# Two reorderings at the start of the attention stage: POOL's powers and DVE's residual rows

## The chip, the cores and the metric

The kernel runs on all 8 cores of one Trainium2 chip, each on its own four sequences, with no exchange between cores. The metric is the device time of the slowest core in microseconds (us). Each core has TensorE (PE), VectorE (DVE), ScalarE (ACT), GpSimd (POOL) and SyncE (SP). Each engine works through its own list of instructions in order, and semaphores order the lists against each other.

## The reference

32 sequences of 256 token ids. Three layers follow each other, all in float32:

```
h = token_tower(x)                      # embedding + MLP, 3 message rounds over 8-token chunks,
                                        # combined = local + bc;  logits = layernorm(combined) @ head_w
h = h + attention(layernorm(h))         # 8 heads of 8, chunks of 128 tokens, decay mask exp(-s*diff),
                                        # out = o @ w_proj + b_proj
h = h + ffn(layernorm(h))               # shared MLP + 8 experts, top 2 by softmax(x @ Wr)
```

where `layernorm(x) = (x - mean) / sqrt(var + 1e-5)`. What matters here is how the first line hands over to the second: the final layernorm of the tower gives h (64 numbers for each token), and the layernorm in front of the attention needs the mean and the variance of each row of h.

## The kernel before

A core holds 1024 tokens, in two halves (h = 0 and 1) of 512. A half is four tiles c2 = 0 to 3 of 128 tokens by 64 numbers, taken in pairs: pair 0 is tiles 0 and 1, pair 1 is tiles 2 and 3. The order on every engine is written out by hand.

Around the change the work of each half is this chain:

1. ACT squares the tower's rows (`a_squares`), whose sums land in `ve_f0` and `ve_f1`.
2. POOL raises them to the power -1/2, one `power` per pair: `rstd_f0`, `rstd_f1` (the final powers).
3. DVE makes the residual rows, `a_hidden(h, g)`: `h_res` from PSUM, `rstd_f` and `hb`, two instructions per pair.
4. DVE takes the rows' statistics: `a_sums` (two BATCH_NORM_STATS2), `stats_merge` (two BATCH_NORM_AGGREGATE), `stats_eps` (one TENSOR_SCALAR into `ve_a0` or `ve_a1`).
5. POOL raises these to the power -1/2: `rstd_a0`, `rstd_a1` (the attention powers).
6. `xn = (h_res - mean) * rstd_a`. Of half 0 DVE makes it (`normalize`), of half 1 POOL does, right behind each of its attention powers.
7. PE transposes `xn`, ACT copies the transpose in float16 to the upper partitions of `xs1` (`a_high`), and DVE writes what float16 left over to the lower partitions, 64 to 127 (`a_low`, L1158). Half 0 is done in two parts, half 1 in one.
8. PE multiplies `xs1` by the query, key and value weights (`b_queries_keys`, `b_values`). ACT copies the results (`qk_hi`) and DVE splits them (`b_split`, L1165): of half 0 the first split stands ahead of `stats_eps("a1", PAIRS[1])`, the other two behind it.
9. PE forms the scores of half 0 (`b_scores(0, n)`, n = 0 to 7, in eight tiles), which wait for all three splits. DVE masks the tiles 0, 2, 3, 4, 6 and 7 (`b_mask`, L1197), POOL masks 1 and 5 (`mask`, L1444), and PE multiplies them with the values (`b_outputs`). Everything after that (projection, residual, feed-forward) follows on PE.

PE has filler matmuls on a tile of zeros, `keep_warm`: 13 ahead of the transposes of half 0, 5 behind them, and 4 ahead of the first scores.

Of the kernel before, what the change touches and what calls it, by code (L numbers as in the profile page):

```python
# [40 lines left out]
HALVES = 2  # L41
# [60 lines left out]
def build(nc, ids, words, small, consts, towerw, attnw, w1, w2, out):  # L102
    with ExitStack() as ctx:
# [133 lines left out]
        def s(name):  # L237
            if name not in SEMS:
                SEMS[name] = ctx.enter_context(nc.semaphore(name))
            return SEMS[name]  # L240
# [24 lines left out]
        def row_bank(h, pair):  # L265
            return 2 * h + pair
# [16 lines left out]
        def token_order(x, part):  # L283

            return x.rearrange("p (m k i) -> p k m i", m=NN, i=RUN)[:, 2 * part[0]:2 * (part[-1] + 1)]

        def transposed(bank, h, part):
            return PS[0:D, bank(h, part[0]), columns(part)].rearrange("p (k m i) -> p k m i", m=NN, i=RUN)
# [711 lines left out]
        def _(dve):  # L1000
# [13 lines left out]
            def stats_sums(key, x, cols=range(C2)):  # L1014
                for k in cols:
                    ch.step(v.bn_stats(st[key][:, k, :], x[k]))
                marks[key, cols[0]] = ch.k

            def stats_merge(key, cols=range(C2)):
                ch.settle(marks[key, cols[0]])  # L1020
                for k in cols:
                    ch.step(v.bn_aggr(mv[key][:, k, :], st[key][:, k, :]))
                marks[key, cols[0]] = ch.k

            def stats_eps(key, cols=range(C2)):
                ch.settle(marks[key, cols[0]])
                k = slice(cols[0], cols[-1] + 1)
                v.tensor_scalar(ve[key][:, k], mv[key][:, k, 1], EPS, None, ALU.add).then_inc(s("stats_" + key), 1)  # L1028

            PAIRS = range(0, 2), range(2, 4)  # L1030
# [102 lines left out]
            def rows(h):  # L1133
                return [h_res[:, h, c2, :] for c2 in range(C2)]

            def a_hidden(h, g):
                key = f"f{h}"
                dve.wait_ge(s("small_read"), 4)
                dve.wait_ge(s("rstd_" + key), g + 1)
                for c2 in PAIRS[g]:  # L1140
                    c0 = (c2 % 2) * TAB + DT
                    v.scalar_tensor_tensor(h_res[:, h, c2, :], PS[:, row_bank(h, g), c0:c0 + D], rstd[key][:, c2:c2 + 1],
                                           hb[:, :], ALU.mult, ALU.add).then_inc(s("a_h"), 1)

            def a_sums(h, g):
                dve.wait_ge(s("a_h"), C2 * h + 2 * g + 2)
                stats_sums(f"a{h}", rows(h), PAIRS[g])

            def normalize(h, key, x, cols=range(C2)):
                dve.wait_ge(s(f"rstd_{key}{h}"), 2 if cols[0] else 1)  # L1150
                for c2 in cols:
                    v.tensor_scalar(x[:, h, c2, :], h_res[:, h, c2, :], mv[f"{key}{h}"][:, c2, 0:1],
                                    rstd[f"{key}{h}"][:, c2:c2 + 1], ALU.subtract, ALU.mult).then_inc(s(f"{key}_xn"), 1)

            def a_low(h, k=0):
                part = PARTS[h][k]
                dve.wait_ge(s("xs1_hi"), 2 * h + k + 1)
                tt(token_order(xs1[D:P, h, :], part), transposed(t1_bank, h, part), token_order(xs1[0:D, h, :], part),  # L1158
                   ALU.subtract).then_inc(s("xs1_lo"), 1)
# [156 lines left out]
            stats_eps("a0", PAIRS[0])  # L1316
            stats_merge("a0", PAIRS[1])
            stats_eps("a0", PAIRS[1])
            a_hidden(1, 0)
            normalize(0, "a", xn, PAIRS[0])  # L1320
            normalize(0, "a", xn, PAIRS[1])
            a_sums(1, 0)
            a_low(0, 0)
            stats_merge("a1", PAIRS[0])
            a_low(0, 1)
            stats_eps("a1", PAIRS[0])
            a_hidden(1, 1)
            a_sums(1, 1)
# [56 lines left out]
        def _(pool):  # L1385
# [10 lines left out]
            def power(key, count, cols):  # L1396
                pool.wait_ge(s("stats_" + key), count)
                g.tensor_tensor(rstd[key][:, cols], ve[key][:, cols], minus_half[:, cols], ALU.pow  # L1398
                                ).then_inc(s("rstd_" + key), 1)

            PAIRS = slice(0, 2), slice(2, 4)
# [57 lines left out]
                g.tensor_tensor(yacc[:, h, :], yacc[:, h, :], yraw(pr) if h == 0 else ytmp[:, pr % 2, :], ALU.add  # L1459
                                ).then_inc(s("y_sum"), 1)  # L1460

            for h in range(HALVES):
                for k in range(2):
                    power(f"f{h}", 2 * (k + 1), PAIRS[k])
            for k in range(2):
                power("a0", k + 1, PAIRS[k])

            for k in range(2):
                power("a1", k + 1, PAIRS[k])
# [146 lines left out]
```

## Time and profile before

| | |
|---|---|
| runs, us | 119.98, 120.29, 118.93 (median 119.98) |
| profiled execution | 120.21 us, span of its slowest core (core 5) 118.7 |
| spans of cores 0 to 7 | 117.7, 116.8, 116.0, 115.7, 117.1, 118.7, 117.2, 116.1 |
| mean granted clock of cores 0 to 7 | 0.986, 0.985, 1.000, 1.000, 0.985, 0.986, 0.985, 1.000 |
| PE busy | 106.6 us (90%) |
| DVE busy | 67.2 us (57%) |
| ACT busy | 66.2 us (56%) |
| POOL busy | 41.2 us (35%) |
| chain that ended last | PE 67%, DVE 10%, issue 7%, POOL 5% |

The profile is of one execution. All times of the rows below count from the span's start on the slowest core, core 5, unless a row says otherwise. A timeline row gives start, length, engine, line and instruction, and in brackets how long the engine had been idle and what it waited for. Where it merges several instructions (x2, x4), the length runs from the start of the first to the end of the last. A DVE instruction can start while the one before it is still writing, so starts can lie closer together than lengths.

### The profile page before, as it was taken

How to read it: one execution, taken by the hardware profiler on the slowest of the kernel's cores; microseconds unless marked ns; L12 is line 12 of the kernel's file. 1: busy time of each engine (PE TensorE's matmuls, PEld its weight loads, DVE VectorE, ACT ScalarE, POOL GpSimd, SP SyncE). 2: the span in 40 equal slices, each digit the busy share in tenths (PEclk: the TensorE clock that was granted, in tenths of full speed). 3: DMA queues.
4: the chain of work that ended last, by engine and by line, in shares of the span. 5: the costliest groups of instructions: out<-in, count | busy, mean ns of one | idle time of the engine just before them, and what ended most of it. 6: DMA issues, size and time to landing. Idle time of an engine off the chain costs nothing.

```text
span 118.7 us, 2806 instructions; the slowest of 8 cores (115.7 to 118.7 us)
## 1 busy us (share of the span) xinstructions
PE 106.6 (90%) x841; PEld 59.7 (50%) x841; DVE 67.2 (57%) x204; ACT 66.2 (56%) x160; POOL 41.2 (35%) x56
## 2 busy tenths in 40 slices
PE   3689997999899898999994999997999999899992
PEld 1177997779687643445552452543344232243371
DVE  1471522053255539899857479961865599365341
ACT  5099647549463593485175577415677756457500
POOL 7351521030110167388504004700480298007500
PEclk9999999999999999999999599999999999999999
DMA  1993019993000000000000000000000000000011
GB/s 28 263 270 139 0 8 240 210 182 101 0 6 0 0 0 0 6 3 3 6 3 0 0 0 6 0 0 0 6 3 0 0 0 0 6 0 3 0 44 44
DMA packets 1774, 4.68 MB, mean 39 GB/s; under 512 B 224, under 2 KB 736, under 8 KB 1632
## 3 DMA queue, kind: packets, MB, share of 16 engines
q1 hardware_dynamic: 1760, 4.51, 15.2%
q8 instruction: 7, 0.11, 0.4%
q14 instruction: 7, 0.06, 0.2%
HBM read 4.24 MB, written 0.26 MB: 38 GB/s over the span
## 4 chain that ended last, share of the span: by engine, by line
PE 67%; DVE 10%; issue 7%; POOL 5%; ACT 4%; DMA 4%; DVEq 0%; SPq 0%; ACTq 0%; POOLq 0%
PE PS L364 63%; DMA sm<-in_small 4%; POOL rstd_f L1398 2%; ACT hT L799 2%; DVE mtok L1261 1%; DVE rw L1258 1%; PE PS L638 1%; ACT square L799 1%; POOL rstd_a L1398 1%; DVE rw L1256 1%; POOL rstd_u L1398 1%; PE PS L526 1%; PE PS L509 1%; DVE rmax L1252 1%; POOL rstd_c L1398 1%
## 5 line engine op out<-in xcount | busy, mean ns | idle before, releaser
L799 ACT ACTIVATE gring<-PS,sm 128x512 f32<-128x512 f32 x36 | 22.9, 682 | 12.8 <-PE PS L364 12.8
L364 PE MATMUL PS<-gring,w_sb 128*64 128x512 f32 x72 | 19.4, 616 | 0.5 <-DVE yacc L1284 0.5
L364 PE MATMUL PS<-idle 128*128 128x128 f16 (+2 forms) x111 | 17.6, 304 | 1.9 <-DVE idle L1036 1.9
L364 PE MATMUL PS<-xs,w_hi 128*128 128x512 f16 x36 | 14.3, 396 | 0.0
L364 PE MATMUL PS<-xs,w_lo 128*128 128x512 f16 x36 | 14.1, 393 | 0.0
L364 PEld LDWEIGHTS PS<-idle 128*128 128x128 f16 x111 | 9.2, 105 | 7.2 <-issue 4.4
L364 PEld LDWEIGHTS PS<-xs,w_hi 128*128 128x128 f16 x36 | 3.5, 98 | 12.2 <-issue 9.9
L1197 DVE TENSOR_TENSOR probs<-PS,decay 128x512 f32<-128x512 f32 x12 | 7.7, 680 | 2.1 <-PE PS L364 2.1
L1444 POOL TENSOR_TENSOR probs<-probs,decay 128x512 f32<-128x512 f32 x4 | 5.1, 1271 | 9.9 <-ACT probs L799 9.8
L1398 POOL TENSOR_TENSOR rstd_c<-ve_c,minus_half 128x2 f32<-128x2 f32 x4 | 2.8, 706 | 12.0 <-DVE ve_c L1028 12.0
L1459 POOL TENSOR_TENSOR yacc<-yacc,ytmp 128x512 f32<-128x512 f32 x3 | 3.8, 1269 | 8.4 <-DVE ytmp L1293 8.4
L1398 POOL TENSOR_TENSOR rstd_u<-ve_u,minus_half 128x1 f32<-128x1 f32 x3 | 1.7, 554 | 14.3 <-ACT square L799 14.3
L364 PEld LDWEIGHTS PS<-gring,w_sb 128*64 128x64 f32 x72 | 3.7, 134 | 4.2 <-issue 3.1
L799 ACT ACTIVATE square<-PS,eps_col 128x128 f32<-128x128 f32 x11 | 3.9, 375 | 2.7 <-PE PS L364 2.5
L799 ACT ACTIVATE qk_hi<-PS 128x512 f16<-128x512 f32 x8 | 4.2, 599 | 2.1 <-PE PS L364 2.0
L364 PE MATMUL PS<-probs,vx 128*32 128x128 f32 x128 | 5.4, 279 | 0.0
L799 ACT ACTIVATE xs<-PS 64x256 f16<-64x256 f32 (+1 forms) x6 | 2.7, 446 | 4.5 <-PE PS L638 2.3
L1110 DVE TENSOR_TENSOR pre<-PS,a_sb 128x128 f32<-128x128 f32 x12 | 2.7, 283 | 4.3 <-ACT a_sb L799 4.3
L799 ACT ACTIVATE o<-PS 64x256 f32<-64x256 f32 x4 | 1.5, 378 | 6.3 <-PE PS L364 6.3
L1272 DVE COPY mb<-PS 128x512 f32<-128x512 f32 x4 | 2.7, 689 | 4.0 <-PE PS L364 4.0
L364 PEld LDWEIGHTS PS<-xs,w_lo 128*128 128x128 f16 x36 | 3.6, 99 | 2.1
L364 PE MATMUL PS<-pre,w2u 128*128 128x128 f32 (+4 forms) x30 | 4.5, 290 | 0.0
(203 smaller groups left out, 231.2 us busy)
## 6 DMA issues: line engine op xcount, KB each, us to landing
w_raw<-in_w SPq DMA_DIRECT2D x2, 576.0 KB, 9.7
tw<-in_towerw SPq DMA_DIRECT2D x1, 608.0 KB, 7.0
w_sb<-in_w SPq DMA_DIRECT2D x1, 576.0 KB, 11.7
wa<-in_attnw SPq DMA_DIRECT2D x1, 388.0 KB, 6.4
words_sb<-in_words SPq DMA_DIRECT2D x1, 320.0 KB, 3.5
tw<-in_towerw SPq DMA_DIRECT2D x1, 320.0 KB, 6.5
cst<-in_consts SPq DMA_DIRECT2D x1, 272.0 KB, 7.1
ids_sb<-in_ids SPq DMA_DIRECT2D x2, 128.0 KB, 5.6
```

The costliest lines, as they stand in the source:

```text
L364: return nc.tensor.matmul(o, lhsT, rhs, start=start, stop=stop, skip_group_check=True)
L509: nc.tensor.transpose(PS[:, B_TRN, 0:NCHUNK], rtok[:, :], ident).then_inc(s("t_T"), 1)
L526: i = nc.tensor.transpose(PS[0:D, t1_bank(h, c2), c2 * P:(c2 + 1) * P], xn[:, h, c2, :], ident)
L638: i = nc.tensor.transpose(PS[0:D, t2_bank(h, c2), c2 * P:(c2 + 1) * P], xn2[:, h, c2, :], ident)
L799: return nc.scalar.activation(o, i, f, **kw)
L1110: tt(pre[:, d, :], PS[:, B_NBR, N0 - d:N0 - d + NCHUNK], a_sb[:, :], ALU.add).then_inc(s("t_pre"), 1)
L1197: tt(probs[:, b, j, :].rearrange("p (a g c) -> p a g c", a=2, g=2), PS[:, score_bank(h, n), :].rearrange("p (a g c) -> p a g c", a=2, g=2) ...
L1252: ch.step(v.tensor_scalar(rmax[:, h, 3, :], rmax[:, h, 2, :], 1.0, None, ALU.add))
L1272: v.tensor_copy(mb[:, h, pr, :], PS[:, weight_bank(h, pr), :]).then_inc(s(f"m_loaded{h}{pr}"), 1)
L1398: g.tensor_tensor(rstd[key][:, cols], ve[key][:, cols], minus_half[:, cols], ALU.pow).then_inc(s("rstd_" + key), 1)
L1444: g.tensor_tensor(p, p, decay[:, 2 * j:2 * j + 2, :].rearrange("p (o g) c -> p o g c", o=1) .broadcast_to([P, 2, 2, CH]), ALU.mult).then_i ...
L1459: g.tensor_tensor(yacc[:, h, :], yacc[:, h, :], yraw(pr) if h == 0 else ytmp[:, pr % 2, :], ALU.add).then_inc(s("y_sum"), 1)
```

## The change

DVE: `a_hidden(1, 0)`, the residual rows of half 1's first pair, moves from ahead of half 0's normalising to behind it, and also behind the first `a_low`. Both `a_low` of half 0 now stand ahead of `a_sums(1, 0)` and `stats_merge("a1", PAIRS[0])`. POOL: half 0's attention powers move ahead of half 1's final powers. No instruction is added, removed or resized, and the lists of PE, ACT and SP are the same.

```diff
             stats_merge("a0", PAIRS[1])
             stats_eps("a0", PAIRS[1])
-            a_hidden(1, 0)
             normalize(0, "a", xn, PAIRS[0])
             normalize(0, "a", xn, PAIRS[1])
+            a_low(0, 0)
+            a_hidden(1, 0)
+            a_low(0, 1)
             a_sums(1, 0)
-            a_low(0, 0)
             stats_merge("a1", PAIRS[0])
-            a_low(0, 1)
             stats_eps("a1", PAIRS[0])
             a_hidden(1, 1)
...
-            for h in range(HALVES):
-                for k in range(2):
-                    power(f"f{h}", 2 * (k + 1), PAIRS[k])
+            for k in range(2):
+                power("f0", 2 * (k + 1), PAIRS[k])
             for k in range(2):
                 power("a0", k + 1, PAIRS[k])
+            for k in range(2):
+                power("f1", 2 * (k + 1), PAIRS[k])
```

On DVE, from the last statistics of half 0 on (`xn` is the normalised half 0, `xs` at L1158 is `a_low`, `h_res` is `a_hidden` of half 1):

```order
 L1028 TENSOR_SCALAR ve_a<-mv_a 128x2
+L1152 TENSOR_SCALAR xn<-h_res,mv_a,rstd_a 128x64 x4
+L1158 TENSOR_TENSOR xs<-PS,xs 64x4x4x16
 L1142 SCALAR_TENSOR_TENSOR h_res<-PS,rstd_f,hb 128x64 x2
-L1152 TENSOR_SCALAR xn<-h_res,mv_a,rstd_a 128x64 x4
+L1158 TENSOR_TENSOR xs<-PS,xs 64x4x4x16
 L1016 BN_STATS st_a<-h_res 128x6 x2
-L1158 TENSOR_TENSOR xs<-PS,xs 64x4x4x16
 L1022 BN_AGGR mv_a<-st_a 128x2 x2
-L1158 TENSOR_TENSOR xs<-PS,xs 64x4x4x16
 L1028 TENSOR_SCALAR ve_a<-mv_a 128x2
```

The pair of `h_res` now stands between the two `a_low`, and the statistics of half 1's first pair start behind both.

On POOL, from the last power of the message rounds on (`rstd_f` are final powers, `rstd_a` attention powers, `xn` the normalised half 1):

```order
 L1398 TENSOR_TENSOR rstd_u<-ve_u,minus_half 128x1
-L1398 TENSOR_TENSOR rstd_f<-ve_f,minus_half 128x2 x4
-L1398 TENSOR_TENSOR rstd_a<-ve_a,minus_half 128x2 x3
-L1473 TENSOR_SCALAR xn<-h_res,mv_a,rstd_a 128x64 x2
+L1398 TENSOR_TENSOR rstd_f<-ve_f,minus_half 128x2 x2
+L1398 TENSOR_TENSOR rstd_a<-ve_a,minus_half 128x2 x2
+L1398 TENSOR_TENSOR rstd_f<-ve_f,minus_half 128x2 x2
```

Two attention powers now stand between the second and the third final power.

## Rows read from the trace of the kernel before

**Rows 1.** Chain that ended last, 49 to 61 us: start, length, what.
```profile
49.05 2.91 PE PS L364 x23
...
54.66 5.12 PE PS L364 x88
...
60.65 0.44 DVE h_res L1205
```

**Rows 2.** Timeline of POOL, 42 to 55 us.
```profile
42.63 2.79 POOL L1398 TENSOR_TENSOR rstd_f<-ve_f,minus_half 128x2 f32<-128x2 f32 x4 [3.51 <-ACT square L799]
...
45.42 0.70 POOL L1398 TENSOR_TENSOR rstd_a<-ve_a,minus_half 128x2 f32<-128x2 f32 x1
...
49.25 0.70 POOL L1398 TENSOR_TENSOR rstd_a<-ve_a,minus_half 128x2 f32<-128x2 f32 x1 [2.44 <-DVE ve_a L1028]
...
54.24 1.27 POOL L1444 TENSOR_TENSOR probs<-probs,decay 128x512 f32<-128x512 f32 x1
```

**Rows 3.** Timeline of DVE, 45 to 49 us.
```profile
45.13 0.15 DVE L1028 TENSOR_SCALAR ve_a<-mv_a 128x2 f32<-128x2 f32 x1
...
45.67 0.17 DVE L1028 TENSOR_SCALAR ve_a<-mv_a 128x2 f32<-128x2 f32 x1
45.84 0.48 DVE L1142 SCALAR_TENSOR_TENSOR h_res<-PS,rstd_f,hb 128x64 f32<-128x64 f32 x2
46.23 0.31 DVE L1152 TENSOR_SCALAR xn<-h_res,mv_a,rstd_a 128x64 f32<-128x64 f32 x1
...
47.76 0.42 DVE L1158 TENSOR_TENSOR xs<-PS,xs 64x256 f16<-64x256 f32 x1
48.21 0.25 DVE L1022 BATCH_NORM_AGGREGATE mv_a<-st_a 128x2 f32<-128x6 f32 x2
48.48 0.42 DVE L1158 TENSOR_TENSOR xs<-PS,xs 64x256 f16<-64x256 f32 x1
48.93 0.17 DVE L1028 TENSOR_SCALAR ve_a<-mv_a 128x2 f32<-128x2 f32 x1
```

**Rows 4.** Timeline of DVE, 49 to 58 us.
```profile
49.58 0.35 DVE L1016 BATCH_NORM_STATS2 st_a<-h_res 128x6 f32<-128x64 f32 x2
50.04 0.25 DVE L1022 BATCH_NORM_AGGREGATE mv_a<-st_a 128x2 f32<-128x6 f32 x2
50.44 0.75 DVE L1165 SCALAR_TENSOR_TENSOR qk<-qk_hi,sm,PS 128x512 f16<-128x512 f16 x1
...
51.91 0.75 DVE L1165 SCALAR_TENSOR_TENSOR qk<-qk_hi,sm,PS 128x512 f16<-128x512 f16 x1
52.57 0.41 DVE L1180 TENSOR_TENSOR qdec<-PS,dec 64x256 f32<-64x256 f32 x1
...
53.45 0.68 DVE L1197 TENSOR_TENSOR probs<-PS,decay 128x512 f32<-128x512 f32 x1
...
56.64 0.67 DVE L1197 TENSOR_TENSOR probs<-PS,decay 128x512 f32<-128x512 f32 x1
57.35 0.69 DVE L1158 TENSOR_TENSOR xs<-PS,xs 64x512 f16<-64x512 f32 x1
```

**Rows 5.** Timeline of PE, 52 to 59 us.
```profile
52.90 0.44 PE L364 MATMUL PS<-qk 32*128 32x128 f16 x16
53.69 0.42 PE L364 MATMUL PS<-vdec,ktok 128*64 128x64 f32 x4 [0.34 <-DVE vdec L1173]
...
57.69 0.40 PE L364 MATMUL PS<-probs,vx 128*32 128x128 f32 x8
...
58.74 0.39 PE L364 MATMUL PS<-xs,wa_hi 128*128 128x512 f16 x1
```

**Rows 6.** Spans and granted clock of two cores.
```profile
core 1: 116.8 us, clock 0.985
...
core 3: 115.7 us, clock 1.000
```

**Rows 7.** Timeline of PE on core 3, at 61.8 us (core 1's row reads the same).
```profile
61.80 0.27 PE L638 MATMUL PS<-sm,xn 128*64 128x128 f32 x1 [1.44 <-DVE xn L1152]
```

## The prediction, made before the changed kernel ran

> **What bounds the kernel now.** I read the chain of waits first. From 54.66 us it runs on PE for 5.12 us without a break, then over DVE's residual at 60.65 and on to the end; before that it crosses the stage that the change touches, where PE starts the query and key products at 49.05 [rows 1]. So two moments count: when PE gets `xs1` of half 0 (49.05), and when it gets on with scores and outputs afterwards. Whatever delays these delays all that follows, since everything later hangs on PE's list. The timelines of POOL, DVE and PE around 45 to 59 us then tell what each of the two moments waits for.
>
> **POOL's order: worth nothing.** Before, the four final powers run from 42.63 to 42.63 + 2.79 = 45.42, and the first attention power starts at 45.42 [rows 2]. It looks as if it had queued behind half 1's final powers. But its input, `ve_a0` of pair 0, is written only at 45.13 + 0.15 = 45.28 [rows 3]. From such a write to POOL's start takes 0.15: `ve_a1` ends at 48.93 + 0.17 = 49.10 [rows 3] and POOL, idle by then, starts at 49.25 [rows 2]. 45.28 + 0.15 = 45.43, the start it has today. The second power follows its sister directly in both orders. So the attention powers stay where they are, gain 0.00; bounds -0.05 and +0.05, by the rounding of these rows. Half 1's final powers move two places back: 45.42 + 2 x 0.70 = 46.82, then 0.70 each, done at 47.52 and 48.22. Their first reader on DVE comes at 48.21 for pair 0 (below) and after 50 for pair 1, so this is hidden, with 0.7 to spare.
>
> **DVE, normalising: worth nothing.** Before, the pair `h_res` sat at 45.84, in the time in which DVE waits for the first attention power, which ends at 45.42 + 0.70 = 46.12; `xn` follows at 46.23 [rows 2, 3]. Without the pair `xn` could start about 0.1 after 46.12, at 46.22. The pair was free filling. The first `a_low` stays at 47.76, since it waits for ACT's copy of a transpose of `xn`, which does not move.
>
> **DVE, the second `a_low`: +0.24.** Before, only the merge lies between the two `a_low`: 47.76, 48.21, 48.48 [rows 3]. Now the pair `h_res` lies there, 0.48 long [rows 3]. What counts is how tightly they pack. Around `a_low` nothing overlaps: the merge starts 0.03 after its end (47.76 + 0.42 = 48.18, then 48.21), `ve_a` 0.03 after the second (48.90, then 48.93) [rows 3], and the big `a_low` of half 1 starts at 57.35, 0.04 after the mask ends at 56.64 + 0.67 = 57.31 [rows 4]. So: `h_res` 48.21 to 48.69, `a_low` 48.72 to 49.14, against 48.90 before. PE's query products started 0.15 after that write (49.05) and now start at 49.29.
> The opposite reading takes the overlap that the two `h_res` have with each other (two of 0.28 in 0.48) for `a_low` as well: it would start at 48.60, only 0.12 late.
> [...]
>
> **DVE, everything behind it: +0.89 at the last split.** Before, half 1's sums ran at 47.36, where DVE otherwise waited for ACT. Now they start behind the second `a_low`. Step by step, with 0.35 for sums, 0.25 for a merge, 0.11 from sums to merge [rows 4], 0.10 from merge to `ve_a` and 0.17 from `ve_a` to `h_res` [rows 3]: sums 49.17 to 49.52, merge 49.63 to 49.88, `ve_a` 49.98 to 50.15 (before 48.93), `h_res` 50.15 to 50.63, sums 50.73 to 51.08, merge 51.19 to 51.44. The first split, which waited for ACT and ran at 50.44, now starts at about 51.40. Splits follow at 0.66 (51.91 to 52.57) [rows 4], with `ve_a` between the first and second taking 0.07: 51.40, 52.13, 52.79, and the last ends at 53.54. Before it ended at 51.91 + 0.75 = 52.66. ACT's inputs for them are only 0.24 late, at about 52.04, so they no longer decide.
>
> **PE: scores +0.89, outputs +0.6.** The scores started at 52.90, 0.24 after the last split [rows 4, 5], with the four fillers just ended. Now they start at 53.79 and PE stands still for that long. Part of it is regained, because behind the scores PE used to wait 0.34 for `vdec` [rows 5] and because its masks had a lead. Two paths lead on:
> - `vdec`: `qdec` moves from 52.57 to 53.45 and is 0.41 long, so `vdec` starts at 53.78 to 53.86 and its 0.29 ends by 54.15. The state product comes 0.15 later, 54.22 to 54.30 instead of 53.69: +0.53 to +0.61.
> - masks: the first mask started 0.55 after the scores (53.45 against 52.90), a little held up by `vdec`; without that I take 0.48, bounds 0.42 and 0.55. It moves to 54.27, +0.82, and the other DVE masks follow in a row. The last, n = 7, moves from 56.64 to 57.46, ends at 58.13, and PE may read it at 58.28. PE read it first at 57.69 [rows 5]: +0.59, bounds +0.53 and +0.66.
>
> The later of the two decides, +0.6. The products of half 1 at 58.74 [rows 5] move to 59.3; their `a_low`, 0.7 to 0.8 late on DVE (57.35 to 58.2, ending at 58.9), still comes in time. POOL: `ve_a1` pair 0 comes 1.05 late, so POOL's mask n = 1 moves from 54.24 to about 55.2 and ends at 56.5, before its reader at 57.01 + 0.6. That is covered by PE's own lateness.
>
> **The sum.** 0.00 (powers) + 0.00 (normalising) + 0.6 (splits and masks; the 0.24 at the query products is contained in it). The profiled execution takes 120.21, so 120.81. It stands 0.23 above the median of the runs, 119.98, and I forecast for a median: **120.6 us**. With the free overlap around `a_low` the same walk gives +0.46; the upper end of the mask term gives +0.66.
>
> **Rivals.**
> - *PE catches up (chance 0.14).* If the masks had more lead than I think, or a later wait of PE on something that does not move takes up the shift, the loss is between 0 and 0.3: 120.0 to 120.3. Against it: after 54.66 the chain shows 5.12 us of PE and then goes straight on over DVE [rows 1].
> - *A second fall of the clock (0.14).* PE now stands still for about 0.9 us ahead of the scores, and 0.2 us more ahead of the query products. In this trace a stop of 1.44 us ahead of the feed-forward's transposes was followed by granted 0.5 on five cores and not on three; core 1 and core 3 both start that transpose at 61.80 [rows 7], and core 1, which lost its clock, ends at 116.8 against 115.7 [rows 6]: a fall costs about 1.05 us. If the new stop brings one more on the slowest core: 119.98 + 0.6 + 1.05 = 121.6. Against it: the stop is shorter, with full products on both sides. [...]
> - *Not slower: the existing fall goes away on the slowest core (0.10).* The stop of 1.44 us stays as long but comes 0.6 us later. The same stop cost a fall on cores 0, 1, 4, 5 and 6 and none on 2, 3 and 7, so when it comes matters. If the core that ends last is spared: 119.98 + 0.6 - 1.05 = 119.5. It decides from the point at which all late cores are spared. The fastest run of before, 118.93, is 1.05 under the median, which would fit such a case.
> - *The change does what it says (0.02).* Attention powers earlier by up to the 0.15 of their hop, all later work with them: 119.8. The rows for `ve_a0` speak against it.
>
> The forecast itself has 0.60.
>
> **How the numbers follow.** The predicted time is the forecast's, 120.6. The range must reach to the spared clock (119.5) and to catching up (120.0), and take in the forecast's bounds with the spread of a median of such runs, some 0.5: 119.4 to 121.2. The second fall is left out. A measurement of this kernel tells about 1%, 1.2 us, from no change. Slower by more: the second fall (0.14) and a few of the forecast's cases with an unlucky median, together 0.17. Faster by more: a spared clock with luck, 0.03. Within 1%: 0.80.
>
> **What the profile of the changed kernel would show.** First attention power on POOL 0.15 after `ve_a0`, no earlier against the final powers than before. Second `a_low` 0.95 behind the first, instead of 0.73. The last split of half 0 about 0.65 later, measured from the query products, and ahead of the first scores an idle PE of about 0.8 us that names DVE's split. First to second half's query products (9.7 us from 49.05 to 58.74) about 0.35 longer. The forecast is wrong if the attention powers start earlier, if the splits are not what the scores wait for, or if the spans move by more than a clock fall.

## The result, and the profile after

The changed kernel takes 120.69 us (median of 18 runs, 120.35 to 120.96); over the same time the kernel before took 119.65. The ratio is 1.0077, with a 95% interval of 1.0060 to 1.0093: 0.9 us slower, 0.7 to 1.1; the two medians are 1.04 apart, within that interval. Executions in which the cores of one die were slowed together are left out of the ratios, of the spans and counts of cores below, and of the times that the experiments give. The result lies in the range of the forecast and has its sign. The forecast's loss of 0.6 us is too small, and its time of 120.6 came close partly because it stood on a median, 119.98, that more runs brought down to 119.65.

The profiled execution took 120.41 us, span 118.9 on core 6. Core 6 runs 0.41 us ahead of core 5 of before at the change: `ve_a0` of pair 0 starts at 44.72 instead of 45.13 [rows 3]. All comparisons below add this 0.41 to times of after.

Cores and granted clock of after (the view of [rows 6]):

```profile
core 2: 116.7 us, clock 1.000
...
core 6: 118.9 us, clock 0.986
core 7: 117.5 us, clock 1.000
```

POOL, core 6, which answers to [rows 2]:

```profile
45.02 1.38 POOL L1398 TENSOR_TENSOR rstd_a<-ve_a,minus_half 128x2 f32<-128x2 f32 x2 [1.39 <-DVE ve_a L1028]
46.33 1.35 POOL L1398 TENSOR_TENSOR rstd_f<-ve_f,minus_half 128x2 f32<-128x2 f32 x2
```

The first attention power starts at 45.02 + 0.41 = 45.43, before at 45.42. POOL now sits idle for 1.39 us ahead of it, in the place where half 1's final powers used to run, and what ends that idle time is DVE's `ve_a`. Nothing had been queued for want of POOL.

DVE, core 6, which answers to [rows 3, 4]:

```profile
44.72 0.15 DVE L1028 TENSOR_SCALAR ve_a<-mv_a 128x2 f32<-128x2 f32 x1
...
45.82 0.31 DVE L1152 TENSOR_SCALAR xn<-h_res,mv_a,rstd_a 128x64 f32<-128x64 f32 x1 [0.39 <-POOL rstd_a L1398]
...
47.35 0.42 DVE L1158 TENSOR_TENSOR xs<-PS,xs 64x256 f16<-64x256 f32 x1 [0.31 <-ACT xs L799]
47.80 0.48 DVE L1142 SCALAR_TENSOR_TENSOR h_res<-PS,rstd_f,hb 128x64 f32<-128x64 f32 x2
48.31 0.42 DVE L1158 TENSOR_TENSOR xs<-PS,xs 64x256 f16<-64x256 f32 x1
48.76 0.35 DVE L1016 BATCH_NORM_STATS2 st_a<-h_res 128x6 f32<-128x64 f32 x2
...
50.94 0.71 DVE L1165 SCALAR_TENSOR_TENSOR qk<-qk_hi,sm,PS 128x512 f16<-128x512 f16 x1
...
52.31 0.73 DVE L1165 SCALAR_TENSOR_TENSOR qk<-qk_hi,sm,PS 128x512 f16<-128x512 f16 x1
...
53.79 0.69 DVE L1197 TENSOR_TENSOR probs<-PS,decay 128x512 f32<-128x512 f32 x1 [0.21 <-PE PS L364]
```

Two idle stretches have opened, 0.39 and 0.31 us: the time that the residual rows and their sums used to fill. The work did not shrink, so it comes out later: the second `a_low` at 48.72 (before 48.48), the last split at 52.72 (51.91), the first mask at 54.20 (53.45).

PE, core 6, which answers to [rows 5, 7]:

```profile
48.87 0.38 PE L364 MATMUL PS<-xs,wa_hi 128*128 128x512 f16 x1 [0.34 <-DVE xs L1158]
...
53.30 0.44 PE L364 MATMUL PS<-qk 32*128 32x128 f16 x16 [0.67 <-DVE qk L1165]
53.72 0.42 PE L364 MATMUL PS<-vdec,ktok 128*64 128x64 f32 x4
...
55.09 0.43 PE L364 MATMUL PS<-probs,vx 128*32 128x128 f32 x8
...
58.90 0.39 PE L364 MATMUL PS<-xs,wa_hi 128*128 128x512 f16 x1
...
63.80 0.49 PE L638 MATMUL PS<-sm,xn 128*64 128x128 f32 x2 [1.44 <-DVE xn L1152]
```

PE's two new stops name what they wait for: the low part of `xs1` and the split. The scores are 0.81 late (53.71 against 52.90), the products of half 1 0.57 late (59.31 against 58.74), the feed-forward's transposes 0.58 late (64.21 against 63.63 on core 5 of before).

### What a shift costs on a core, and what on the slowest core

For each core I took the time from one fixed matmul in the last message round (the 251st of PE's list) to the end of its span, apart for cores that keep granted 1.0 through the feed-forward's start and for cores that fall to 0.5 there:

| kernel | kept | fell |
|---|---|---|
| before, two profiled executions | 79.30 to 79.35 (8 cores) | 80.25 to 80.61 (8 cores) |
| changed | 79.90, 79.96 | 81.04 to 81.25 (6 cores) |

So a core that keeps its clock loses 0.6 us, which is the forecast's number, and a fall costs 0.9 to 1.3. But the slowest core of a run loses more: its median span went from 118.05 (10 runs of before) to 119.1 (17 runs of the changed kernel). The experiments below are about these 0.6 us and about the rest, 0.3 us by the ratio and up to 0.5 by the medians.

### The profile page after: what moved, and what is told of

Same layout as the page of the kernel before. It is cut to its first block, busy times and chain, and to the rows that moved or that the text cites. A ratio compares the mean times of both kernels' runs of the same rounds, so it can differ in the third digit from the quotient of the medians.

```text
span 118.9 us, 2806 instructions; the slowest of 8 cores (116.7 to 118.9 us)
## 1 busy us (share of the span) xinstructions
PE 107.1 (90%) x841; PEld 60.2 (51%) x841; DVE 67.3 (57%) x204; ACT 66.2 (56%) x160; POOL 41.1 (35%) x56
## 4 chain that ended last, share of the span: by engine, by line
PE 64%; DVE 12%; issue 8%; ACT 5%; DMA 3%; POOL 3%; DVEq 1%; SPq 0%; ACTq 0%; POOLq 0%
PE PS L364 61%; DMA sm<-in_small 3%; ACT hT L799 2%; DVE mtok L1261 1%; DVE rw L1258 1%; PE PS L638 1%; ACT square L799 1%; ACT qk_hi L799 1%; DVE h_res L1142 1%; DVE rw L1256 1%; POOL rstd_u L1398 1%; PE PS L526 1%; PE PS L509 1%; PE PS L385 1%; DVE rmax L1252 1%
```

## The experiments

Two theories. **Walk**: DVE's list delays the last split, through it scores and masks, 0.57 us from half 1's products on; POOL's order gives nothing. **Falls**: the rest comes from granted clock, because a shift of that size makes the latest cores lose theirs. Rivals: POOL's order or the late query products matter by themselves; the rest is work that every core has.

**The kernel before, again** (no edit).

> The kernel before, unchanged, so that the granted clock and span of each core in each of its runs can be set beside those of the changed kernel. Both theories: the same time, ratio 1.000 within 0.2%. Theory A (the 0.3 to 0.4 us by which the measured loss exceeds the 0.6 us that the two traces show comes from which cores lose their clock): in some of its runs the last core keeps its clock or falls at full lead, and the slowest core's span scatters more than the changed kernel's, with fewer cores per run below 0.99. Theory B (the excess is work or waiting that every core has): as many cores below 0.99 in both, and the spans of cores with the same clock differ by 0.9 to 1.0 us.

Measured: 119.61 us, ratio 1.000 (0.997 to 1.003). Over 10 of its runs 3.7 cores per run were below 0.99, against 4.65 over 17 runs of the changed kernel; the count alone does not carry the loss, as the kernel with 7 fillers further down lost as much with 3.8. Its slowest core ended between 117.4 and 118.2 in eight runs and at 118.8 and 118.9 in two; that of the changed kernel between 118.8 and 119.4 in all 17. One of its cores shows what separates the groups. Core 3 of its profiled execution, by span and mean granted clock:

```profile
core 3: 117.4 us, clock 0.997
```

its PE at the feed-forward's transposes:

```profile
63.53 0.27 PE L638 MATMUL PS<-sm,xn 128*64 128x128 f32 x1 [1.44 <-DVE xn L1152]
```

and its stretches from 63 to 69 us (busy time of PE, its weight loads, DVE, ACT and POOL with counts; the third number from the end is the granted clock):

```profile
63.00:66.00 3.00, 2.24 (x13) 1.34 (x14) 2.18 (x8) 1.57 (x4) 0.65 (x1) 1.00 0.00 0
66.00:69.00 3.00, 2.99 (x31) 1.49 (x30) 2.03 (x5) 1.96 (x4) 0.00 (x0) 1.00 0.00 0
```

And the slowest core of the first profile of before, core 5, its PE and the same stretches:

```profile
63.63 0.27 PE L638 MATMUL PS<-sm,xn 128*64 128x128 f32 x1 [1.44 <-DVE xn L1152]
```

```profile
63.00:66.00 3.00, 2.18 (x12) 1.39 (x13) 2.18 (x8) 1.52 (x5) 0.75 (x2) 0.89 0.00 0
66.00:69.00 3.00, 3.00 (x26) 1.34 (x24) 0.91 (x3) 1.60 (x3) 0.00 (x0) 0.54 0.00 0
```

Both are late cores: they reach the transposes at 63.53 and 63.63, behind the same stop of 1.44 us. One keeps its clock and ends at 117.4, the other falls and ends at 118.7. So a late core of before can get away; Theory falls asks whether it still can after the change.

**DVE's new order alone**, POOL as before.

```diff
-            a_hidden(1, 0)
             normalize(0, "a", xn, PAIRS[0])
             normalize(0, "a", xn, PAIRS[1])
+            a_low(0, 0)
+            a_hidden(1, 0)
+            a_low(0, 1)
             a_sums(1, 0)
...
```

> DVE in the changed order, POOL in the order of before. My theory (POOL's order is worth nothing, because the attention powers wait for their inputs either way): the same time as the changed kernel, 0.9 us over before (ratio 1.006 to 1.010), first attention power 0.15 us after ve_a0 pair 0. Rival (POOL's order earns or costs something that the DVE order hides): 0.3 us or more away from the changed kernel.

Measured: 120.64 us, 1.0089 (1.0056 to 1.0122), cores that kept their clock 79.90 to 79.92. On every core the scores and half 1's products start when they do in the changed kernel, 15.5 and 21.1 us after the fixed matmul. The whole loss is DVE's; POOL's reordering on top of it changes nothing.

**POOL's new order alone**, DVE as before.

```diff
-            for h in range(HALVES):
-                for k in range(2):
-                    power(f"f{h}", 2 * (k + 1), PAIRS[k])
+            for k in range(2):
+                power("f0", 2 * (k + 1), PAIRS[k])
             for k in range(2):
                 power("a0", k + 1, PAIRS[k])
+            for k in range(2):
+                power("f1", 2 * (k + 1), PAIRS[k])
```

> POOL in the changed order, DVE in the order of before. My theory: half 1's residual rows now stand on DVE ahead of the normalising and wait for a final power that ends 47.52 instead of 44.72 (by the slow core's clock of before), so normalising starts about 1.6 us later (47.9 instead of 46.2) and everything behind it too, less what the masks and splits regain: 1.2 to 1.7 us over before, ratio 1.010 to 1.014. Rival (an earlier attention power helps by itself): no slower than before, 0.998 to 1.002.

Measured: 120.94 us, 1.0132 (1.0084 to 1.0179). On its DVE (core 0):

```profile
46.47 0.48 DVE L1142 SCALAR_TENSOR_TENSOR h_res<-PS,rstd_f,hb 128x64 f32<-128x64 f32 x2 [1.70 <-POOL rstd_f L1398]
```

The rows stand idle 1.70 us for the final power, and the normalising behind them waits with them: query products 1.70 us later than before (12.51 after the fixed matmul, before 10.81), the cores that kept their clock 81.01 to 81.14, 1.7 more. So the two halves of the change belong together: POOL's order without DVE's is the worst of all, and DVE's without POOL's is as good as both. No core fell behind the stop of 1.44 us in this profile. Three fell earlier, around half 0's transposes, ahead of which PE now waits 1.96 us instead of 0.26, and these three are its slowest: part of this kernel's loss is clock, by another stop.

**Both low parts ahead of the rows.**

```diff
             a_low(0, 0)
-            a_hidden(1, 0)
             a_low(0, 1)
+            a_hidden(1, 0)
             a_sums(1, 0)
```

> As the changed kernel, but both low parts of half 0 stand together ahead of half 1's residual rows, so that the query products start when they did before (second low part 0.68 behind the first, no 0.24 lateness). Half 1's rows and statistics start 0.2 to 0.3 later than in the changed kernel. Theory splits (the loss comes through DVE's list into the last split and the masks, not through the late query products): the last split, the first scores and the time come 0.2 to 0.35 us later than in the changed kernel, 1.2 us over before (1.010). Theory queries (the late start of the query products sets it): 0.2 us faster than the changed kernel.

Measured: 121.28 us, 1.0139 (1.0087 to 1.0191), 0.6 to 0.7 us over the changed kernel. The query products start 10.76 after the fixed matmul, 0.29 earlier than in the changed kernel (11.05) and no later than before (10.81), yet the scores start 15.77 after it (changed 15.48, before 14.67) and half 1's values are 0.87 late instead of 0.57. The theory of the splits holds: an earlier start of the query products is worth nothing, 0.3 us more on DVE's list costs 0.3 us on the cores that keep their clock (80.16 to 80.22). The time lost some 0.3 us more than that, and the few runs leave this excess uncertain. One part of it may be what is seen on core 0: PE's stop ahead of the scores had grown to 1.26 us, on all cores, and on this one the clock fell behind it for two stretches in a row (granted 0.56, 0.50 and 0.80 from 54 to 63 us). Core 0 was not the slowest of this profile, but each of the five runs has one to three such cores, with a mean clock of 0.97, and in two of them such a core ended last. PE's timeline, and the stretches:

```profile
52.16 0.44 PE L364 MATMUL PS<-qk 32*128 32x128 f16 x16 [1.26 <-DVE qk L1165]
```

```profile
54.00:57.00 3.00, 3.00 (x34) 1.42 (x34) 2.79 (x6) 1.07 (x2) 2.73 (x3) 0.56 0.01 3
57.00:60.00 3.00, 3.00 (x43) 1.89 (x42) 1.53 (x3) 0.00 (x0) 0.00 (x0) 0.50 0.02 5
```

**Only the rows moved, the low parts as before**, POOL changed.

```diff
-            a_hidden(1, 0)
             normalize(0, "a", xn, PAIRS[0])
             normalize(0, "a", xn, PAIRS[1])
+            a_hidden(1, 0)
             a_sums(1, 0)
             a_low(0, 0)
```

> Changed order on POOL, and on DVE half 1's first residual rows moved behind the normalising, with everything else in the order of before (sums, low part, merge, low part). My walk: rows 47.36 to 47.84 by the clock of before's slow core, sums to 48.29, low parts 48.32 and 49.05, query products 0.57 late, and the split chain not behind ACT's copies, so all later work is 0.57 late as well, by another way than in the changed kernel: the same time as the changed kernel within 0.2 us (1.007 to 1.010). Rival (the low parts' place matters more than the rows'): 0.3 us or more away from it.

Measured: 121.38 us, 1.0139 (1.0098 to 1.0179): slower than I expected, and the walk had missed a wait. DVE and POOL on core 4:

```profile
46.76 0.54 DVE L1152 TENSOR_SCALAR xn<-h_res,mv_a,rstd_a 128x64 f32<-128x64 f32 x2
47.44 0.48 DVE L1142 SCALAR_TENSOR_TENSOR h_res<-PS,rstd_f,hb 128x64 f32<-128x64 f32 x2
```

```profile
46.59 1.36 POOL L1398 TENSOR_TENSOR rstd_f<-ve_f,minus_half 128x2 f32<-128x2 f32 x2
```

The last `xn` starts at 46.99, and the rows could follow 0.22 behind it, but start at 47.44, 0.45 behind it and 0.10 behind the end of the first of the two final powers (47.33). Half 1's values are 0.79 late, not 0.57. These 0.22 us are less than the 0.7 by which the time exceeds the changed kernel's; the rest, from four runs, stays open.

**The same with POOL as before.**

> As the kernel with half 1's first residual rows moved alone behind the normalising, but POOL in the order of before. That kernel shifted its later work by 0.79 us, and its trace has the rows 0.23 us after the last normalising, where the final power of half 1 had just ended. Theory (POOL's changed order costs 0.23 us there): the rows start right behind the normalising, half 1's values are 0.57 us late instead of 0.79, and the time is that of the changed kernel, ratio 1.007 to 1.009. Rival (the rows wait for something else): 0.79 late and about 1.012 as before.

Measured: 120.69 us, 1.0088 (1.0054 to 1.0122), half 1's values 0.57 to 0.59 late, cores that kept their clock 79.88 to 79.89. The missing 0.22 us was POOL's order. With POOL as before the rows start 0.22 behind the last `xn` (core 6):

```profile
47.15 0.47 DVE L1142 SCALAR_TENSOR_TENSOR h_res<-PS,rstd_f,hb 128x64 f32<-128x64 f32 x2
```

There the last `xn` starts at 46.93. With POOL's new order, rows placed right behind the normalising meet a final power that has moved two places back. In the changed kernel the first `a_low` stands in between and covers it.

**The kernel before with late scores.**

```diff
-            keep_warm(3, 4, 512, True)
+            keep_warm(3, 8, 512, True)
             for n in range(4):
                 b_scores(0, n)
```

> The kernel before with its own order on DVE and POOL, and 8 instead of 4 fillers ahead of the first scores, which delays the scores by 0.86 us less what is idle there. Theory (late scores give 0.57 us behind the masks, and any such shift makes the latest cores fall): query products on time, scores about 0.8 later, half 1's products 0.5 to 0.6 later, and the time as the changed kernel, ratio 1.007 to 1.009. Rival (the excess belongs to DVE's and POOL's new order): only the shift, ratio 1.004 to 1.005.

Measured: 120.58 us, 1.0068 (1.0041 to 1.0094). The query products are on time (10.81), the scores 0.70 late, half 1's values 0.48, and the cores that kept their clock end at 79.81 to 79.83, 0.5 late. A shift of 0.5 us made from nothing but four fillers, with DVE and POOL in their old order, costs 0.8 us, and its slowest cores end at 118.6 to 119.4 like those of the changed kernel. The rival, that the excess belongs to the new order, expected 1.004 to 1.005, and the interval's low end does not exclude it; the medians, 1.0 us apart, and the slowest cores speak for the theory. One of its cores shows the limit of "late cores fall": core 2, later than all others (its transposes start at 64.07), kept its clock and ended at 118.0.

**The stop ahead of the scores filled, in the changed kernel** (7 fillers instead of 4 at the same place).

> The changed kernel with 7 instead of 4 fillers ahead of the first scores, which end before the last split does, so that PE stands still there for 0.1 to 0.2 us instead of 0.8. Theory (that stop costs no clock; the falls come behind the later stop of 1.44 us): the same as the changed kernel, ratio 1.006 to 1.009, and falls only behind the later stop. Rival (the new stop takes part in the falls): fewer cores below 0.99 per run and 0.3 us or more faster than the changed kernel.

Measured: 120.56 us, 1.0079 (1.0048 to 1.0111), the cores that kept their clock 79.86 and 79.89. The stop had shrunk from 0.67 to 0.03 us and the scores start when they did. No gain that the runs can tell from none (3.8 cores below 0.99 per run, slowest cores 118.4 to 119.4), and in the profiles of the changed kernel and of DVE's order alone, with the stop of 0.67 unfilled, all falls came behind the later stop: that new stop is not where the clock is lost.

**The stop of 1.44 us filled**, in the kernel before and in the changed one.

```diff
+            keep_warm(2, 12, 256, True, 256)
             c_transposes(0)
             b_take_high(1)
```

> The kernel before, with 12 filler matmuls of 256 columns (0.11 us each, 1.3 us) in PE's stop of 1.44 us ahead of the feed-forward's transposes of half 0. Theory falls (the changed kernel's excess over 0.57 us comes from late cores that now lose their clock behind this stop): no core shows granted 0.5 behind this stop, and the time is 0.8 to 1.2 us below before, ratio 0.990 to 0.993. Theory same cost on every core: the fillers only occupy idle time, the same as before.

> The changed kernel with the same 12 fillers at the same place. Theory falls: with no fall left in either, it is slower than the filled kernel before by 0.57 us alone, the shift that every core shows in the two traces (so about 0.995 to 0.998 of the kernel before, while the filled before is at 0.990 to 0.993). Theory same cost on every core: slower than the filled before by the full 0.9 to 1.0 us.

Measured: before with fillers 118.81 us, 0.9924 (0.9903 to 0.9944); changed with fillers 119.36 us, 0.9976 (0.9944 to 1.0007). In none of the 17 runs compared is a core below 0.99. PE on core 3 of the filled kernel before, and its stretches:

```profile
61.71 1.48 PE L364 MATMUL PS<-idle 128*128 128x256 f16 x12
63.21 0.49 PE L638 MATMUL PS<-sm,xn 128*64 128x128 f32 x2
```

```profile
63.00:66.00 3.00, 2.75 (x18) 1.47 (x17) 2.25 (x7) 1.72 (x4) 0.33 (x1) 1.00 0.00 0
66.00:69.00 3.00, 2.99 (x35) 1.64 (x33) 2.03 (x6) 2.13 (x4) 0.00 (x0) 1.00 0.03 5
```

The fillers end before the transposes, which start with no idle time ahead of them, and the clock stays at 1.00 where it had been 0.54. All eight cores of this kernel end 79.26 to 79.32 after the fixed matmul, those of the changed one 79.84 to 79.89. The cores differ by 0.57 us and the two medians by 0.55; resampling the 6 and 11 runs leaves 0.2 to 0.75 for the latter, which does not reach the 0.9 to 1.0 of the rival. With the falls gone, the change costs its walk. So the loss splits into 0.6 us of delay, which all cores show, and a rest of 0.3 to 0.5 that belongs to the clock; the size of this rest is known only that roughly. The filled kernel before is also the fastest of this study, 0.8% under the kernel before.

### Which cores fall

The stop of 1.44 us is there, unfilled and at about the same place, in nine profiled executions: both of before, and those of the changed kernel, DVE's order alone, the low parts together, the two with the rows moved alone, late scores and the 7 fillers. That makes 72 cores, of which one had fallen earlier. On the other 71 the clock, where it fell, fell between 0.65 and 1.95 us after the first transpose behind the stop.

What decides is seen best on the 26 of these cores whose clock first rose late, 9.3 to 11.2 us into the span. On 23 of them it fell behind the stop, and each time 54.61 us after that first rise, in before as in the changed kernels:

| kernel, core | clock first rises | transposes start | clock falls |
|---|---|---|---|
| before, core 5 | 10.75 | 63.63 | 65.36, 1.73 after them |
| changed, core 6 | 10.71 | 63.80 | 65.32, 1.52 after them |
| DVE's order alone, core 6 | 11.16 | 64.27 | 65.77, 1.50 after them |
| before again, core 3 | 11.02 | 63.53 | kept; 54.61 after its rise is 2.10 after them |

So on the 23 cores the instant of the fall kept its 54.61 us behind the rise, with the transposes anywhere from 62.60 to 64.33, and a delay of 0.6 us moves the stop against it. The 23 that fell have this instant 0.75 to 1.73 us after the first transpose. The three that kept their clock have it at 2.10 (core 3 above) and twice at 0.62 (core 2 of DVE's order alone, core 4 of the low parts together). The four late-rising cores of the two filled kernels have it at 1.13 to 1.79 and kept their clock: there the fillers stood in the stop.

A delay can thus spare a core as well as cost it its clock. What speaks for a cost on the slowest core is that the latest ones have the latest instants: in before one at 2.10 got away and the next, at 1.73, fell; in the changed kernel and in the one with DVE's order alone all six cores that rose after 9.5 us fell, the latest, at 11.16, with 1.50. That fits the spans of the runs, where the changed kernel's slowest core ends at 118.8 or later every time. It is read from one profile of each kernel: the fillers show that the rest of the loss is clock; that it is the latest cores of before that get away is seen on one core and otherwise inferred from spans.

## Why the prediction was right or wrong

- **POOL's order, 0.00: right.** The attention power starts at 45.43, and DVE's order alone gives the changed kernel's time. The slack of 0.7 us for the final powers was right as well, and the experiment that took it away paid 1.7.
- **Normalising, 0.00: right.** `xn` at 46.23 in both.
- **Second `a_low`, +0.24: right.** 48.31 + 0.41 = 48.72, as worked out. It starts 0.03 after the rows in front of it end (47.80 + 0.48 = 48.28), and the sums behind it start 0.03 after its end (48.73, then 48.76). The free overlap, that of the two `h_res` with each other (two of 0.28 in 0.48), would have given 48.60. Both kernels' rows show that it is absent around `a_low`; why, no run here shows.
- **Last split, +0.89: 0.1 too high.** It ends at 52.31 + 0.73 + 0.41 = 53.45 instead of 53.54. The first split already starts at 51.35 instead of 51.40, and a split that does not wait for ACT takes 0.71 to 0.73, not 0.75. Measured from the query products the last one starts 0.58 later, not 0.65.
- **Masks and outputs, +0.6: right in size, set at another mask.** First mask +0.75 (forecast 0.82), half 1's products +0.57, the span of a core +0.6. The idle PE ahead of the scores was 0.67 instead of 0.8. The forecast let the last mask, n = 7, decide, and the path over `vdec` bring 0.53 to 0.61. The state product is only 0.44 late (53.72 + 0.41 = 54.13, before 53.69). The rest is added at the second mask on DVE, n = 2:

```profile
54.40 0.68 DVE L1197 TENSOR_TENSOR probs<-PS,decay 128x512 f32<-128x512 f32 x1
```

This mask ends at 55.08, and PE's first product with values starts at 55.09, in before at 54.93: 0.57 late. From there to half 1's products PE has no idle time and the lateness stays the same, so the last mask held nothing up. That both places give 0.6 is in part luck.
- **The sum for the kernel: too small, 0.6 for 0.9 to 1.0.** The step that failed is the one from a core's delay to the slowest core's time. I took it as one to one, and made the clock a rival instead of a term. In that rival I named the new stops as the place of a further fall; at their size here they cost none (the 7 fillers). And the rival on the existing fall had the mechanism and the price (1.05, measured 0.9 to 1.3) but leaned to the wrong side: I asked whether a shift could spare the core that ends last, where the profile of before had one late core that fell and no sign of the one that gets away. A term for it would have had to add the 0.3 to 0.5 us that the fillers took away again.
- **The predicted time, 120.6 for 120.69:** its closeness is luck, two errors of opposite sign: a base 0.3 too high (119.98 for 119.65) and a loss 0.4 too small (0.6 for the 1.04 between the medians).

## What to carry to other kernels

The residual rows and their sums sat in waits of their own engine and cost nothing where they were: `xn` starts at 46.23 and the first `a_low` at 47.76 with them and without, and waits of 0.39 and 0.31 us opened in their place. Before moving such an instruction, look for the idle time that opens in its place and for what it now stands in front of. Before putting a producer earlier, see whether its queue or its input is what it waits for: here the input was written 0.15 us before the start, and its earlier place in the queue gained nothing (45.43 against 45.42). And where a stop of PE is followed by a lower granted clock on some cores and not on others, as the one of 1.44 us was here by granted 0.5, a small delay upstream can cost more on the slowest core than on any one core (0.9 to 1.0 us here for a delay of 0.6); fill the stop first, then measure.

## What the runs showed of the hardware

Behind the same stop of 1.44 us on PE a core lost 0.9 to 1.3 us of later work, or nothing. On the cores whose clock had risen late it turned on the instant 54.61 us behind that rise: with this instant 0.75 to 1.73 us after the first transpose the granted clock fell to 0.5, with 0.62 and 2.10 it stayed at 1.00. With twelve fillers in the stop it stayed at 1.00 there on all 16 profiled cores of the two filled kernels.

The records of the granted clock have two levels, 0.5 and 1.00, and PE's rows follow them: on core 5 of before, whose clock first rises at 10.75, two fillers of 256 columns take 0.61 us from 10.28 and 0.38 us from 10.95.

POOL's order alone delayed the work by 1.7 us and took 1.3% more time, but no core of its profile fell behind this stop, so more delay need not mean more falls there.
